# Loads beside the attention issued in 256 KB pieces, on eight cores

**Profile.** How to read it: one execution, slowest core, us unless ns; L and a number is a source line. 1 busy time by engine, 2 the same in 40 slices (tenths; PEclk the granted TensorE clock), 3 DMA queues, 4 the chain that set the end, 5 groups by cost and what they waited for, 6 DMA issues and landing times.

```text
span 3641.3 us, 66837 instructions; the slowest of 8 cores (3570.6 to 3641.3 us)
## 1 busy us (share of the span) xinstructions
PE 3273.5 (90%) x24576; PEld 1896.0 (52%) x24576; DVE 1835.2 (50%) x3286; ACT 816.6 (22%) x914; POOL 43.2 (1%) x84
## 2 busy tenths in 40 slices
PE   3899799989899699999888989999849999999999
PEld 3556466464656366464646556464625444444444
DVE  4645456546456355565454555555427443444433
ACT  4722223223223132232222223223212000000000
POOL 0000000000000000000000000000000000000000
PEclk8999899999999899999989999999979999999999
DMA  8546785776776957766767667666687644444433
GB/s 230 189 102 102 122 138 112 142 123 122 134 124 127 121 99 136 142 112 141 134 87 143 114 115 146 109 138 123 121 245 160 215 157 151 133 165 164 162 115 108
DMA packets 809035, 502.54 MB, mean 138 GB/s; under 512 B 667024, under 2 KB 734608, under 8 KB 792976
## 3 DMA queue, kind: packets, MB, share of 16 engines
q1 hardware_dynamic: 795808, 380.83, 48.0%
q0 software_dynamic: 12912, 117.45, 15.2%
HBM read 305.16 MB, written 83.89 MB: 107 GB/s over the span
## 4 chain that ended last, share of the span: by engine, by line
PE 69%; DMA 23%; SPq 4%; ACT 1%; DVE 1%; issue 1%; DVEq 0%; ACTq 0%
PE pj_ps L481 26%; PE pj_ps L487 23%; DMA pt_big<-p_big 15%; PE pj_ps L477 9%; PE o_ps L531 6%; DMA pt_sm<-p_sm 6%; PE s_ps L511 5%; SPq L296 2%; DMA x_t<-x 1%; ACT xT L577 1%; PE tr_ps L442 1%; DVE bn L632 1%; SPq L299 1%; DMA mos_sb<-mos_rep 0%; DMA ast<-s_at 0%
## 5 line engine op out<-in xcount | busy, mean ns | idle before, releaser
L481 PE MATMUL pj_ps<-xT,W 128*128 128x512 bf16 x6144 | 1410.9, 384 | 2.0 <-ACT xT L569 2.0
L481 PEld LDWEIGHTS pj_ps<-xT,W 128*128 128x128 bf16 x6144 | 603.8, 99 | 713.0 <-issue 38.8
L487 PE MATMUL pj_ps<-W,xT 128*128 128x512 bf16 x4096 | 891.0, 380 | 4.2 <-DVE y L722 4.2
L700 DVE TENSOR_REDUCE ngm<-s_ps 128x1 f32<-128x128 f32 (+15 forms) x512 | 661.1, 1291 | 55.4 <-DVE s_ps L698 3.6
L487 PEld LDWEIGHTS pj_ps<-W,xT 128*128 128x128 bf16 x4096 | 401.0, 98 | 486.7 <-issue 8.1
L706 DVE RECIPROCAL rcp<-o_ps 128x1 f32<-128x1 f32 x512 | 86.0, 168 | 1050.3 <-PE o_ps L531 1050.3
L477 PE MATMUL pj_ps<-W,xT 128*128 128x128 bf16 x8192 | 489.4, 222 | 0.0
L477 PEld LDWEIGHTS pj_ps<-W,xT 128*128 128x128 bf16 x8192 | 478.4, 99 | 13.8 <-issue 0.6
L604 ACT ACTIVATE p_big<-s_ps,ngm 128x1024 bf16<-128x1024 f32 (+7 forms) x256 | 189.6, 740 | 1282.5 <-DVE ngm L700 851.4
L531 PE MATMUL o_ps<-v,pt_big 128*128 128x129 bf16 x3200 | 242.4, 224 | 171.5 <-DMA pt_big<-p_big 155.8
L511 PE MATMUL s_ps<-kT,qT 128*128 128x512 bf16 (+3 forms) x1280 | 328.3, 354 | 2.1 <-ACT p_big L604 1.2
(11 more groups left out here) (44 smaller groups left out, 930.8 us busy)
## 6 DMA issues: line engine op xcount, KB each, us to landing
W<-wqkv POOLq DMA_DIRECT2D x64, 1024.0 KB, 9.7
s_at<-at_st SPq DMA_DIRECT2D x512, 64.0 KB, 2.0
Wf<-x SPq DMA_DIRECT2D x16, 2048.0 KB, 8.9
xst<-x SPq DMA_DIRECT2D x128, 256.0 KB, 3.0
ast<-s_at SPq DMA_DIRECT2D x128, 256.0 KB, 3.4
out<-xst SPq DMA_DIRECT2D x128, 256.0 KB, 2.3
W<-wf POOLq DMA_DIRECT2D x7, 4096.0 KB, 13.4
x_t<-x SPq DMA_DIRECT2D x12, 2048.0 KB, 11.3
```

The lines of the kernel that those rows point to most:

```text
L481: ins = pe.matmul(ps[:], W[:, w_slot(4 * g + kind), k, :], xT[:, 4 * tc:4 * tc + 4, k, :], start=(k == 0), stop=(k == NK - 1))
L487: ins = pe.matmul(ps[:], xT[:, tt, k, :], wb[:, :, k, :], start=(k == 0), stop=(k == NK - 1))
L700: v.reduce_max(ngm[:, n % 4:n % 4 + 1], s_ps[:, base:base + nl], AXX, negate=True).then_inc(mx_done, 1)
```

**Timings so far.**

| what | value |
|---|---|
| median of 3 runs | 3777.43 us (3609.62, 4008.81, 3777.43) |
| the profiled execution: its time | 3642.95 us |
| its span (slowest of the 8 cores, core 6) | 3641.3 us; the cores 3570.6 to 3641.3 us |
| TensorE matmul busy | 3273.5 us (90%) |
| VectorE / ScalarE busy | 1835.2 us (50%) / 816.6 us (22%) |
| mean granted TensorE clock, core 6 | 0.962 of full speed |
| chain that ended last: TensorE / DMA | 69% / 23% |
| W<-wqkv, 64 loads of 1024 KB | 9.7 us from issue to landing (median) |
| Wf<-x, 16 loads of 2048 KB | 8.9 us |
| xst<-x, 128 loads of 256 KB, 2 KB rows | 3.0 us |

**Reference program.**

```python
xn = _layernorm(x, axis=-1)
# attention: q, k, v = xn @ W.T + b; causal softmax over 2048; one kv head serves two q heads
# ffn: x_int8 = clip(round(xn / s)), s = rowmax(|xn|) / 127
#      y = (x_int8 @ w_int8.T) * matmul_out_scale ; out = fp16(y) * weight_scale * fp16(s)
x = x + attn(xn) + ffn(xn)
```

**Modification.** The weight blocks from the sixth on are loaded in eight pieces of 256 KB (2 KB rows in the float32 source), of which the first two are issued when the slots of W are free and each other one after one more attention item. The reload of x is cut into eight pieces of 256 KB, one for each item. FFN weights are loaded in quarters of a subblock, interleaved with the last projection weights, and s_xqT comes back tile by tile. The last subblock has four semaphores of its own, waited for inside the first FFN slot. The first x tile of the ramp comes in four pieces, and bn_stats waits for each. VectorE's normalise and max of the four parts of a quantised tile take turns.

```diff
@@ block.sync
-            def load_q(t):
-                if t == 0:
+            def load_q(t, j):
+                if t == 0 and j == 0:
                     sp.wait_ge(pj_done, 16)
-                else:
+                if t >= 1 and j == 0:
                     for k in range(4):
                         sp.wait_ge(qt_ld[k], 16 * t)
                         sp.wait_ge(xq_st[k], 16 * t)
-                sp.dma_start(out=Wf[:, 4:8, :].rearrange("p a b -> p (a b)"),
-                             in_=x[t * 128:(t + 1) * 128, :]).then_inc(q_ld, 16)
+                sp.dma_start(out=q_in(j // 2)[:, (j % 2) * 512:(j % 2) * 512 + 512],
+                             in_=x[t * 128:(t + 1) * 128, j * 512:(j + 1) * 512]
+                             ).then_inc(q_ld[j // 2], 16)
...
-                if o == 0:
-                    load_q(t)
+                if 0 <= o < 8:
+                    load_q(t, o)
...
-            load_x(0)
+            for j in range(4):
+                sp.dma_start(out=x_in(0)[:, j * 1024:(j + 1) * 1024],
+                             in_=x[0:128, j * 1024:(j + 1) * 1024]).then_inc(x0_ld[j], 16)
@@ block.gpsimd
-            for b in range(64):
-                if b < 4:
-                    gp.wait_ge(norm_done, b + 1)
-                elif b < 6:
-                    gp.wait_ge(pj_done, slot_of(0, b - 4, 3) + 1)
-                else:
-                    gp.wait_ge(pj_done, slot_of((b - 2) // 4, (b - 2) % 4, 3) + 1)
-                gp.dma_start(out=W[:, w_slot(b), :, :],
-                             in_=wqkv[b].rearrange("p (k m) -> p k m", k=NK)
+            def load_w(b, j):
+                gp.dma_start(out=W[:, w_slot(b), 4 * j:4 * j + 4, :],
+                             in_=wqkv[b][:, j * 512:(j + 1) * 512].rearrange("p (k m) -> p k m", k=4)
                              ).then_inc(w_ld[w_slot(b)], 16)
...
+            def load_sub(j, i, sem):
+                src = wf[0].rearrange("p (j k m) -> p j k m", j=4, k=NK)
+                gp.dma_start(out=W[:, j, 8 * i:8 * i + 8, :],
+                             in_=src[:, j, 8 * i:8 * i + 8, :]).then_inc(sem, 16)
+
+            def load_xq(tt):
+                for i in range(4):
+                    gp.dma_start(out=xT[:, tt, 8 * i:8 * i + 8, :],
+                                 in_=s_xqT[tt][:, i * 1024:(i + 1) * 1024].rearrange("p (k m) -> p k m", k=8)
+                                 ).then_inc(xq_ld[tt], 16)
+
+            for b in range(4):
+                gp.wait_ge(norm_done, (1, 2, 4, 7)[b])
+                for j in range(8):
+                    load_w(b, j)
+            for b in range(4, 6):
+                gp.wait_ge(pj_done, slot_of(0, b - 4, 3) + 1)
+                for j in range(8):
+                    load_w(b, j)
+            for b in range(6, 64):
+                first = slot_of(b // 4, b % 4, 0)
+                gp.wait_ge(pj_done, first - 4)
+                if b == 62:
                     for k in range(4):
                         gp.wait_ge(qt_ld[k], 16 * NT)
                         gp.wait_ge(xq_st[k], 16 * NT)
...
+                for j in range(8):
+                    if j >= 2:
+                        gp.wait_ge(sc_done, 2 * (first - 4 - RAMP_SLOTS) + j)
+                    load_w(b, j)
+                    if b >= 62 and j % 2 == 0:
+                        load_sub(b - 60, j // 2, w_ld[b - 60])
+            gp.wait_ge(pj_done, slot_of(15, 2, 3) + 1)
+            for i in range(4):
+                gp.wait_ge(sc_done, 2 * (FFN0 - 4 - RAMP_SLOTS) + i + 1)
+                load_sub(0, i, w_ld[0])
+            for tt in range(4):
+                gp.wait_ge(pj_done, slot_of(15, 3, 0) + 1)
+                gp.wait_ge(sc_done, 2 * (FFN0 - 3 - RAMP_SLOTS) + (1, 2, 4, 5)[tt])
+                load_xq(tt)
+            gp.wait_ge(pj_done, FFN0)
+            for i in range(4):
+                load_sub(1, i, sub1_ld[i])
+            for tt in range(4, NT):
+                gp.wait_ge(pj_done, slot_of(15, 3, tt // 4) + 1)
+                gp.wait_ge(sc_done, 2 * (FFN0 - 4 + tt - RAMP_SLOTS) + 1)
+                load_xq(tt)
@@ block.tensor
+                    if nb == 0 and tt == 0:
+                        pe.wait_ge(sub1_ld[qd], 16)
@@ block.vector
-                if 3 <= o < 7:
-                    k = o - 3
-                    if k == 0:
-                        v.wait_ge(q_ld, 16 * (t + 1))
+                if 3 <= o < 11 and o % 2 == 1:
+                    k = (o - 3) // 2
+                    v.wait_ge(q_ld[k], 32 * (t + 1))
...
-                if 7 <= o < 11:
-                    k = o - 7
+                if 3 <= o < 11 and o % 2 == 0:
+                    k = (o - 4) // 2
```

More of the change, by code:

```diff
@@ L157, in build_nc @@
         const_ld = semaphore("const_ld")
+        x0_ld = [semaphore(f"x0_ld{i}") for i in range(4)]
         x_ld = [semaphore(f"x_ld{i}") for i in range(3)]
@@ L160, in build_nc @@
         w2_ld = semaphore("w2_ld")
+        sub1_ld = [semaphore(f"sub1_ld{i}") for i in range(4)]
         bn_done = semaphore("bn")
@@ L169, in build_nc @@
         ev_dve = semaphore("ev_dve")
-        q_ld = semaphore("q_ld")
+        q_ld = [semaphore(f"q_ld{i}") for i in range(4)]
         qn_done = semaphore("qn")
@@ L180, in build_nc @@
         xq_st = [semaphore(f"xq_st{i}") for i in range(4)]
-        xq_ld = [semaphore(f"xq_ld{i}") for i in range(4)]
+        xq_ld = [semaphore(f"xq_ld{i}") for i in range(NT)]
         pj_done = semaphore("pj")
@@ L213, in x_turn @@
         def x_turn(tt):
-            return X_BUF[:tt].count(X_BUF[tt])
+            return X_BUF[1:tt].count(X_BUF[tt])
         def x_before(tt):
@@ L380, in _ @@
             gp.iota(iota32[:], pattern=[[-1, 128]], base=0, channel_multiplier=1).then_inc(iota_done, 1)
-            for b in range(64):
-                if b < 4:
-                    gp.wait_ge(norm_done, b + 1)
-                elif b < 6:
-                    gp.wait_ge(pj_done, slot_of(0, b - 4, 3) + 1)
-                else:
-                    gp.wait_ge(pj_done, slot_of((b - 2) // 4, (b - 2) % 4, 3) + 1)
-                gp.dma_start(out=W[:, w_slot(b), :, :],
-                             in_=wqkv[b].rearrange("p (k m) -> p k m", k=NK)
-                             ).then_inc(w_ld[w_slot(b)], 16)
[L392 to L395, removed]
+            def load_w(b, j):
+                gp.dma_start(out=W[:, w_slot(b), 4 * j:4 * j + 4, :],
+                             in_=wqkv[b][:, j * 512:(j + 1) * 512].rearrange("p (k m) -> p k m", k=4)
+                             ).then_inc(w_ld[w_slot(b)], 16)
+            def load_sub(j, i, sem):
[19 more added lines that the diff above has]
+                if b == 62:
                     for k in range(4):
@@ L455, in begin_slot @@
                     if tc == 0:
-                        pe.wait_ge(w_ld[w_slot(b)], 16 * (1 if b < 4 else b // 2))
+                        pe.wait_ge(w_ld[w_slot(b)], 128 * (1 if b < 4 else b // 2))
                 else:
@@ L459, in begin_slot @@
                     nb, tt = f // NT, f % NT
-                    if nb == 0 and tt % 4 == 0:
-                        pe.wait_ge(xq_ld[tt // 4], 16)
+                    if nb == 0:
+                        pe.wait_ge(xq_ld[tt], 64)
                     if tt == 0:
                         if nb == 0:
-                            for j in range(4):
-                                pe.wait_ge(w_ld[j], 16 * (32 if j < 2 else 2))
+                            pe.wait_ge(w_ld[0], 128 * 31 + 64)
+                            pe.wait_ge(w_ld[2], 128 + 64)
+                            pe.wait_ge(w_ld[3], 128 + 64)
                         elif nb % 2 == 0:
-                            pe.wait_ge(w_ld[0], 16 * (32 + nb // 2))
+                            pe.wait_ge(w_ld[0], 128 * 31 + 64 + 16 * (nb // 2))
                         else:
@@ L629, in stats @@
                 xt = x_in(tt)
-                v.wait_ge(x_ld[X_BUF[tt]], 16 * (x_turn(tt) + 1))
+                if tt >= 1:
+                    v.wait_ge(x_ld[X_BUF[tt]], 16 * (x_turn(tt) + 1))
                 for j in range(8):
+                    if tt == 0 and j % 2 == 0:
+                        v.wait_ge(x0_ld[j // 2], 16)
                     ins = v.bn_stats(bn6[:, j, :], xt[:, j * 512:(j + 1) * 512])
```

**After the run.** Run time went down by 6.3%.

The kernel before took 3609.62 and 3649.86 us; the kernel after took 3396.91, 3397.77 and 3408.72 us. The ratio is 0.937, with a 95% interval of 0.924 to 0.9501. The profiled execution after took 3408.72 us, its slowest core (core 7) 3407.0 us.

A forecast was written before the change was run, and what follows sets the result against it. TensorE was taken to set the pace, stopped by transposes held up by bulk loads. From 3643 us, 223 us at transposes, 12 at FFN weights and 45 of clock gave 3363, predicted as 3360 us, range 3290 to 3470.

The forecast's parts named there:

- What bounds the kernel: Between the ramp and the last attention item TensorE sets the pace, stopped 262 us at transposed probabilities by bulk loads.
- The example: Middle part: one transpose issued 3 us after a 1 MB weight load took 27.23 us; TensorE stood 29.6 us.
- Why pieces fit: From 2720 to 2790 us, three 256 KB transfers a slot left TensorE busy 69.76 of 70 us; pieces should fit likewise.
- The terms for the attention: At the transposes 223 of 262 us go, at the first FFN weights 12 of 15.6 us, by the clock 45 us.
- The sum: Over the whole run: 3643 - 223 - 12 - 45 = 3363 us.
- clock term: Over the whole run, fewer stalls let the clock fall less: 92 us at most, half taken, 45 us.
- The x tile in four pieces: In the ramp: gives nothing, because bn_stats waits for mos_sb, queued behind both x tiles.
- The way to a slower kernel: At the transposes: each waits for copies in flight, 500 pieces cost 0.9 us, 262 us stay: 4090 us; slower 0.02.

**Why the prediction was right in direction and too large in size.**

The main cause of the gain is the spacing of the bulk loads. Before, 2 MB of weights, and at times 2 MB of x with them, were handed to the DMA engines at once, and the DMA transposes of the probabilities that TensorE waits for were held up. With the same pieces issued back to back, eight at a time, the kernel took 3637.97 to 3656.57 us, a ratio of 1.0044 [1.0008, 1.008] to the kernel before; spaced one every half slot it took 3396.91 to 3408.72 us, a ratio of 0.937 [0.924, 0.9501].

- **What bounds the kernel.** The prediction put TensorE's 262 us of waits for transposed probabilities down to bulk loads. That held: they are 47.5 us after. With weight blocks whole the middle part, from the first score to the first FFN matmul, grew by 145 us, with the reload of x whole by 64 us. The example was misread, though. The stall of 29.6 us was laid to one weight load and a transpose issued 3 us behind it. TensorE waited for another transpose, issued 4.4 us ahead of that weight load and 0.7 us behind a reload of x, which landed 37.6 us after its issue. With either of the two loads in pieces the longest wait for a transpose was 5.9 us (weight blocks whole) or 5.5 us (reload whole).
- **Why pieces fit.** The forecast rested on a stretch in which three 256 KB transfers a slot ran beside the same transposes and cost nothing, and it said that the pieces have that size and that rate. The rate was the half that counts more: with the same size and no spacing the kernel took 3637.97 to 3656.57 us. The size was not idle either. With spaced pieces of 256 KB in 16 rows of 16 KB in place of 128 rows of 2 KB the kernel took 3436.28 to 3453.5 us, and its middle part was 46 us longer.
- **The terms for the attention.** 235 us of waits (223 at the transposes, 12 at the first FFN weights) and 45 us for a clock that falls less were forecast, 280 us in all. The waits of these two kinds fell by 214.5 and 13.0 us. Between the first score and the first FFN matmul the idle time of TensorE fell by 254.2 us and its busy time by 43.2 us, 297.4 us in all, and the granted clock rose from 0.96 to 0.99.
- **The step that failed.** The sum put at nothing what the change does at the two ends, the ramp and the border to the FFN, and took its clock term, 45 us, over the whole run; on the slowest core that term came out three times too large. TensorE's busy time fell by 14.6 us there: 43.2 us in the middle part, less 16.8 us lost in the ramp (granted clock 0.81 after 0.88) and 11.8 us behind the first FFN matmul (0.98 after 1.00). On cores 1 and 3, whose ramps were not slow, it fell by 30.1 and 44.9 us. The idle time of the slowest core fell by 219.7 us where 235 us were forecast, with 19.9 us of new waits for weight blocks in the ramp. Counted by parts, the ramp grew by 23.3 us and the FFN part by 39.8 us, 63 us that the sum had no term for.
- **The border.** Before, TensorE waited 39.0 us for pt_big and 15.6 us for weights between 2600 us and the first FFN matmul at 2719.3 us. After, these waits are 45.0 us: 11.2 and 2.6 us ahead of the first FFN matmul at 2445.2 us and 31.2 us behind it, where there had been 0.8 us. So most of what the FFN part lost had moved there. On these loads the change did little: s_xqT comes back in four pieces of 256 KB for each tile, issued back to back within 2.1 us, and pt_big landed after a median of 8.0 us beside them (2450 to 2600 us), against 3.8 us early in the FFN part of the kernel before (2725 to 2825 us). That these bursts of four are the reason is likely by the burst of eight, but no run spaces them. With the loads of both ends as before the FFN part was 38 us shorter and the middle part 32 us longer (medians over the cores), and the kernel took 3362.95 to 3367.95 us.
- **The ramp.** The kernel after loads its first weight blocks in pieces too, eight back to back, and issues the third and fourth one and three tiles later. On five kernels with these ramp loads the median ramp was 208 to 212 us, against 204.4 us before and 205.4 us with the loads as before, so the loads cost some 4 to 8 us. The rest of the 23.3 us is a lower clock: the four cores of one die had a ramp of 228 to 229 us at a granted clock of 0.77 to 0.81, the others 209 to 215 us at 0.86 to 0.88. Why that die ran slower there stays open.
- **The x tile in four pieces** was said to give nothing, because VectorE waits for mos_sb first. So it was: bn_stats began at 19.37 us before and at 19.75 us after, with the same releaser.

```profile
19.75 2.47 DVE L659 BATCH_NORM_STATS2 bn<-x_t 128x6 f32<-128x512 f32 x4 [17.86 <-DMA mos_sb<-mos_rep]
```

- **The way to a slower kernel**, in which some 500 pieces each cost 0.9 us at a transpose, did not happen. The landings of pt_big did get slower, from a median of 3.2 to 4.3 us, but stayed within the slack: in the middle part TensorE waited 16.3 us for transposes in all.
- **The size.** From 3643 us a fall of 283 us was forecast, to 3360 us (the terms add up to 280); the profiled spans fell by 234.3 us, and the median over all four executions is 3403.24 us, inside the range of 3290 to 3470 us and 43 us above its point. The forecast ratio, 3360 / 3643 = 0.922, lies just below the measured interval.

The Trainium skill ("DMA: Bandwidth & Descriptors", section "Rules for kernel authors") names 128 partitions and at least 1 MiB per DMA for the highest bandwidth. What counted here was not the bandwidth of the load: the kernel with spaced pieces, each landing 128 KB, ended sooner than the one with weight loads that land 1 MB each, 3396.91 to 3408.72 against 3537.11 us. A weight block has four slots of time to come, some 36 us, and a transpose about one item, some 4.5 us.

**What to carry to other kernels.**

Where small transfers on the critical path share the DMA engines with bulk loads that have time to spare, cut the bulk and tie each piece to the progress of the consumer; pieces issued back to back gave nothing and can be worse than the whole load. Look at which large loads are issued together, since two of them can cost more than the sum of each alone: 2.3 us for a weight load and 3.1 us for a reload, each whole beside the other in pieces, and 12.3 us on average over the eight places where both met whole. Treat every place at which such a change moves a load as a term of its own, and look at the parts on both sides of a border together: here the FFN part alone says that the cut cost 38 us, while 32 us of it had only moved across the border.

**What the runs showed of the hardware that was not expected.**

- Two bulk loads from different queues that meet can stretch each other and everything else: at six of eight such places the weight load, which lands in 9.7 us by the median, took 11.0 to 33.2 us, and TensorE stood 3.9 to 29.6 us; at the other two it took 10.8 and 10.9 us and TensorE stood 2.0 and 1.0 us. What made the difference stays open.
- A transpose can be held up by a load that is issued after it: the one of the longest stall was issued 4.4 us ahead of the weight load and landed after 37.6 us, while behind reloads that no weight load followed it took 6.4 to 10.3 us.
- In the longest stall a transpose's 256-byte packets took 262 ns instead of 26 ns each. The Trainium skill ("DMA: Bandwidth & Descriptors", section "Queues, rings and completion order") says that a DMA engine takes turns between its queues a packet at a time. The records agree in that packets of both queues ran side by side in the stall. The 8 KB packets alone, 117 of 1217 ns over 16 engines, are 8.9 us per engine and do not fill the 26 us; the records of SyncE's queue, the transposes above all, fill 93% of it.
- Eight loads of 256 KB issued within 4 us hurt the transposes more than one load of 2 MB: in the middle part 3.8 us of waits per block (213.7 / 56) against 2.3 (131.1 / 56), and 7.9 us when each of the eight had 16 rows of 16 KB.
- The clock follows the stalls: with TensorE idle from 1241 to 1267 us the granted clock was 0.53, the lower of the two levels (1.2 GHz of 2.4) nearly throughout, and removing the idle time gave back 43.2 us of busy time beside it.
